# Three products in place of four in the last two interference steps, with VectorE's sums of weights and zero marks

**Profiler page.** The page is one execution under the profiler, slowest core; times in us unless marked ns, Lnnn a source line. Parts: engine busy times, 40 slices in busy tenths (PEclk is TensorE's granted clock), DMA queues, the critical chain, the costliest instruction groups (busy, mean ns, idle before and its releaser), DMA issues.

```text
span 422.9 us, 5621 instructions; the slowest of 8 cores (419.0 to 422.9 us)
## 1 busy us (share of the span) xinstructions
PE 396.3 (94%) x2184; PEld 317.2 (75%) x2184; DVE 285.2 (67%) x436; ACT 282.9 (67%) x436; POOL 25.5 (6%) x30
## 2 busy tenths in 40 slices
PE   0797999799999999999999899999999999999997
PEld 0575667588777867786888687776678888888987
DVE  2568877898898788789584743523666568879721
ACT  3458756899969898787595979798565362322224
POOL 4300000000000000000000000000000025223000
PEclk9989999999999999999999999999999999999999
DMA  8999999999999999999999722220261076740000
GB/s 211 248 354 325 316 337 346 340 346 346 335 341 341 322 341 339 347 338 349 329 339 305 270 102 101 99 101 2 82 219 26 0 259 228 249 160 2 1 2 0
DMA packets 13876, 96.16 MB, mean 227 GB/s; under 512 B 1717, under 2 KB 1734, under 8 KB 2454
## 3 DMA queue, kind: packets, MB, share of 16 engines
q1 hardware_dynamic: 13546, 95.46, 66.9%
q0 software_dynamic: 304, 0.35, 0.4%
HBM read 95.80 MB, written 0.00 MB: 227 GB/s over the span
## 4 chain that ended last, share of the span: by engine, by line
PE 50%; DMA 23%; DVE 14%; ACT 8%; issue 2%; SPq 1%; ACTq 0%; DVEq 0%
DMA raw<-w1r 10%; PE low_banks L1130 9%; DVE w_lo L741 8%; PE high_banks L1246 7%; DMA raw<-w1i 7%; PE low_banks L1116 5%; PE low_banks L1077 5%; ACT w_hi L438 4%; PE high_banks L1077 4%; DMA raw<-w2i 3%; DMA raw<-w2r 3%; PE high_banks L1222 3%; PE low_banks L1222 3%; PE low_banks L1310 2%; DVE hs L782 2%
## 5 line engine op out<-in xcount | busy, mean ns | idle before, releaser
L741 DVE TENSOR_TENSOR w_lo<-raw,w_hi 128x1024 fp32r<-128x1024 f32 x144 | 169.5, 1220 | 62.0 <-ACT w_hi L438 61.8
L438 ACT CAST w_hi<-raw 128x1024 fp32r<-128x1024 f32 x144 | 143.5, 1050 | 42.1 <-DMA raw<-w1r 22.6
L1077 PE MATMUL low_banks<-w_hi,x_hi 128*128 128x512 f32 x64 | 28.1, 439 | 17.3 <-DVE w_lo L741 17.2
L1077 PE MATMUL low_banks<-w_hi,hs 128*128 128x512 f32 x128 | 42.1, 399 | 1.3 <-DVE w_lo L741 1.3
L1077 PE MATMUL high_banks<-w_hi,hs 128*128 128x512 f32 x128 | 41.7, 397 | 0.5 <-DVE w_lo L741 0.5
L1130 PE MATMUL low_banks<-hs,w_hi 128*128 128x512 f32 x128 | 40.5, 397 | 1.4 <-DVE hs L782 1.4
L1077 PEld LDWEIGHTS low_banks<-w_hi,x_hi 128*128 128x128 f32 x64 | 12.8, 200 | 24.3 <-issue 13.0
L1077 PEld LDWEIGHTS low_banks<-w_hi,hs 128*128 128x128 f32 x128 | 24.0, 188 | 8.4 <-DVE w_lo L741 2.5
L1077 PEld LDWEIGHTS high_banks<-w_hi,hs 128*128 128x128 f32 x128 | 24.0, 188 | 7.1 <-issue 1.2
L1130 PEld LDWEIGHTS low_banks<-hs,w_hi 128*128 128x128 f32 x128 | 23.6, 188 | 7.3 <-DVE hs L782 1.8
L1077 PE MATMUL high_banks<-w_hi,x_hi 128*128 128x512 f32 x64 | 26.1, 407 | 2.3 <-DVE w_lo L741 2.3
(11 more groups left out here) (213 smaller groups left out, 691.1 us busy)
## 6 DMA issues: line engine op xcount, KB each, us to landing
raw<-w1r SPq DMA_DIRECT2D x16, 1024.0 KB, 17.2
raw<-w1i SPq DMA_DIRECT2D x16, 1024.0 KB, 14.7
raw<-w2r SPq DMA_DIRECT2D x16, 1024.0 KB, 14.9
raw<-w2i SPq DMA_DIRECT2D x16, 1024.0 KB, 14.8
raw<-w_plain SPq DMA_DIRECT2D x14, 1024.0 KB, 5.2
raw<-w_split SPq DMA_DIRECT2D x8, 1024.0 KB, 13.4
raw<-x SPq DMA_DIRECT2D x1, 1024.0 KB, 13.7
a_sum<-w_plain SPq DMA_DIRECT2D x1, 1024.0 KB, 6.9
```

The costliest lines, as they stand in the source:

```text
L438: act.copy(words(h)[0], unit_raw(u)[:, half * HALF:(half + 1) * HALF]).then_inc(S["w_hi_ready"], 1)
L741: dve.tensor_tensor(lo, unit_raw(u)[:, half * HALF:(half + 1) * HALF], hi, ALU.subtract)\
L1077: mm = pe.matmul(bank(4 * e + c), x[a_][:, k, :], w[b_][:, chunk * 512:(chunk + 1) * 512], start=k + j == 0, stop=k == KT - 1 and j == 2)
```

**Timings so far.**

| | before |
|---|---|
| median time of 3 runs | 423.94 us (423.82 to 424.01) |
| profiled execution: time, span | 424.73 us, 422.9 us |
| PE busy | 396.3 us (94%) |
| DVE busy | 285.2 us (67%) |
| ACT busy | 282.9 us (67%) |
| POOL busy | 25.5 us (6%) |
| mean granted TensorE clock, this core | 0.996 |

**Computes.**

```python
R = einsum('bnd,ned->bne', attn_r, int_Wr) - einsum('bnd,ned->bne', attn_i, int_Wi)
I = einsum('bnd,ned->bne', attn_r, int_Wi) + einsum('bnd,ned->bne', attn_i, int_Wr)
phase = arctan2(Ii * Rj - Ri * Ij, Ri * Rj + Ii * Ij)
f = cos(phase) * strength[..., None]          # B x 4 x 4 x 512
sup_r = einsum('bijd,bjd->bd', f, R)
sup_i = einsum('bijd,bjd->bd', f, I)
...                                           # norm, measurement, layer norm, gelu
h = relu(concatenate([z, r_x], axis=1) @ W_top1 + b_top1)
h = relu(h @ W_top2 + b_top2)
y = h @ W_top3
```

**Change tried.** Steps 6 and 7 use three products like the others. Their sums of weights are made by VectorE behind `interfere(4)` and `interfere(5)`, and their R and I are formed by VectorE; ScalarE's copies of them and the late imaginary parts (`im_late`) go. In step 6 TensorE issues the weighing of the third token's pairs ahead of the third product. VectorE's first four strength products stand ahead of n2 in step 6, the second four behind it. The adding of zero marks for pairs goes from GpSimd to VectorE. The first late top weights get a home of their own and load after step 3, the second load after step 7. Left out of the diff: an indentation and the shape of `neg`.

```diff
@@ -91,7 +91,6 @@
 
 LENGTHS = ((0, 0), (0, 1), (1, 0), (1, 1))
 SUP_AFTER = 2 * N - 2
-FOUR_FROM = 2 * N - 2
 ROOT_AFTER, EXP_AFTER = (2, 1), (2, 2)
 
 BQ_R, BQ_I, BK_R, BK_I, BV_R, BV_I, BO_R, BO_I, POST_G, POST_BE, B_TOP1, TOP_COLS = range(12)
@@ -231,7 +230,7 @@
             shared = sb("shared_product", [P, 2, DH], F32, late)
             with ExitStack() as same:
                 sums_last = sb("w_sums_last", [P, 2, HALF], F32, same)
-                im_late = sb("im_and_minus_im", [P, 2, DT, DH], F32, same)
+                top_first = sb("top_first", [P, DT, D], F32, same)
             sup_t = sb("sup_t", [P, 3, DT, P], F32, late)
             ta = sb("ta", [P, D], F32, late)
             tb = sb("tb", [P, D], F32, late)
@@ -244,12 +243,14 @@
             td = sb("td", [P, D], F32, late)
         yy = prod[:, 0, 0:3, :]
         x_home = sums_mid[:, 0:1, :]
-        top_homes = (a_sum, a_im)
+        top_homes = (top_first, a_im)
 
         def sum_of(s):
 
             if s < 2:
                 return (sup[:, :, :].rearrange("p j c -> p (j c)"), squares[:, :, :, :].rearrange("p h j c -> p (h j c)"))[s]
+            if s >= 6:
+                return (sums_mid[:, 1, :], sum_of(1))[s - 6]
             return sums_mid[:, s - 2, :] if s < 4 else sums_last[:, s - 4, :]
 
         def cols_of(half):
@@ -271,9 +272,9 @@
             h_hi_ready h_lo_ready top_x_done x1_copied x_again_loaded
             s_copied s_turned s_hi_ready s_lo_ready
             proj_done proj_free score_done score_free scored root_ready exp_in exp_ready rows_made blocks_ready
-            spread_done w_made o_made o_copied o_rest o_done a_ready as_ready im_late_ready dve
+            spread_done w_made o_made o_copied o_rest o_done a_ready as_ready dve
             roots_in sum_made shared_done shared_copied products_done ri_ready squared n2_ready y_ready y2_ready diag_made
-            zero_made pz_ready xx_ready pair_w prod_made pairs_added sup_made sup_turned sup_re_t sup_im_t lengths norm_in norm_ready
+            zero_made xx_ready pair_w prod_made pairs_added sup_made sup_turned sup_re_t sup_im_t lengths norm_in norm_ready
             meas_done meas_sq amp_in amp_ready post_done var2_ready std2_ready z2_ready
             z2_turned z2_t_ready topz_done h1_t_ready top2_done h2_t_ready y_done y_ready_out""".split()
         S = {name: sem("s_" + name) for name in names}
@@ -371,7 +372,7 @@
 
             def load_top(m):
 
-                sp.wait_ge(S["products_done"], FOUR_FROM)
+                sp.wait_ge(S["products_done"], 2 * N if m else N)
                 sp.dma_start(top_homes[m].rearrange("p k c -> p (k c)"), w_plain[2 + m]).then_inc(top_loaded[m], 16)
 
             sp.wait_ge(S["bias_zeroed"], 1)
@@ -396,13 +397,8 @@
 
                 half, n = divmod(s, N)
                 at = cols_of(half)
-                first, k = pair_at(n)
                 pool.wait_ge(S["n2_ready"], s + 1)
                 pool.tensor_scalar(zero[:, n, at], cos[:, n, at], TINY, None, ALU.is_equal).then_inc(S["zero_made"], 1)
-                if n:
-                    pool.wait_ge(S["zero_made"], s + 1)
-                    pool.tensor_tensor(pair_zero[:, first:first + k, at], zero[:, 0:n, at],
-                                       zero[:, n:n + 1, at].broadcast_to([P, n, DH]), ALU.add).then_inc(S["pz_ready"], 1)
 
             pool.memset(ident[:, :], 0.0).then_inc(S["ident_step"], 1)
             pool.wait_ge(S["ident_step"], 1)
@@ -562,19 +558,6 @@
                     for j in range(N):
                         act.activation(diag[:, i, j, :], ident[:, :], ACT.Identity,
                                        scale=strength[:, i, j:j + 1]).then_inc(S["diag_made"], 1)
-
-            def imaginary_late(mt):
-
-                src = bank(O_I_BANK[mt]).rearrange("p (g n b) -> p n g b", g=GROUPS, n=N)[:, 2:N]
-                for j, (scale, bias) in enumerate(((1.0, cols[:, BO_I, :]), (-1.0, neg[:, 1, :]))):
-                    act.activation(im_late[:, j, mt, :].rearrange("p (n g b) -> p n g b", n=2, g=GROUPS), src, ACT.Identity,
-                                   bias=bias[:, mt:mt + 1], scale=scale).then_inc(S["im_late_ready"], 1)
-
-            def products_out(s):
-                half, n = divmod(s, N)
-                act.wait_ge(S["products_done"], s + 1)
-                act.copy(ri[:, :, n, cols_of(half)], bank(4 + s % 2).rearrange("p (j c) -> p j c", j=2))\
-                   .then_inc(S["ri_ready"], 1)
 
             def shared_out(s):
                 act.wait_ge(S["shared_done"], s + 1)
@@ -632,8 +615,7 @@
             act.wait_ge(S["cols_loaded"], 16)
             for n in range(N):
                 s_copy(1, n)
-            act.mul(neg[:, 0, :], cols[:, BK_I, :], -1.0).then_inc(S["neg_made"], 1)
-            act.mul(neg[:, 1, :], cols[:, BO_I, :], -1.0).then_inc(S["neg_made"], 1)
+            act.mul(neg[:, :], cols[:, BK_I, :], -1.0).then_inc(S["neg_made"], 1)
             for n in range(N):
                 s_words(1, n)
             ahead = [divmod(h, 2) for h in range(2 * V_I + 2, 2 * SPLIT)]
@@ -644,7 +626,7 @@
                 del ahead[:count]
 
             split_ahead(3)
-            act.wait_ge(S["neg_made"], 2)
+            act.wait_ge(S["neg_made"], 1)
             for ft in range(DT):
                 for idx in range(4):
                     query_key_out(ft, idx)
@@ -681,14 +663,8 @@
 
             act.activation(small[:, 7:8], eps[:, :], ACT.Abs_reciprocal_sqrt).then_inc(S["roots_in"], 1)
             for s in range(2 * N):
-                if s < FOUR_FROM:
-                    shared_out(s)
-                else:
-                    products_out(s)
+                shared_out(s)
                 phasor(s)
-                if s < 2:
-                    for mt in (2 * s, 2 * s + 1):
-                        imaginary_late(mt)
             lengths(0)
             turned(1, (0,))
             for k in range(1, 4):
@@ -892,14 +868,22 @@
                 if t is not None:
                     c.wait(c.k)
                     c.step(dve.tensor_tensor(pairs, *both(cos), ALU.mult))
+                if s is not None and s >= SUP_AFTER:
+                    interfere(s)
+                if s == SUP_AFTER:
+                    a = c.step(dve.tensor_tensor(products, *both(sin), ALU.mult))
+                    terms(0, 0)
                 if s is not None:
                     dve.wait_ge(S["squared"], s + 1)
                     dve.scalar_tensor_tensor(n2, n2, TINY, y, ALU.max, ALU.add).then_inc(S["n2_ready"], 1)
+                if t is not None and s != SUP_AFTER:
+                    a = c.step(dve.tensor_tensor(products, *both(sin), ALU.mult))
                 if t is not None:
-                    a = c.step(dve.tensor_tensor(products, *both(sin), ALU.mult))
+                    dve.wait_ge(S["zero_made"], t + 1)
+                    c.step(dve.tensor_tensor(pair_zero[:, first:first + k, at_t], zero[:, 0:k, at_t],
+                                             zero[:, m:m + 1, at_t].broadcast_to([P, k, DH]), ALU.add))
                 if s == SUP_AFTER:
-                    for part in range(2):
-                        terms(0, part)
+                    terms(0, 1)
                     for part in range(2):
                         add_pairs(0, part)
                     for part in range(2):
@@ -915,7 +899,6 @@
                     b = c.step(dve.scalar_tensor_tensor(y, y2, 3.0, y, ALU.subtract, ALU.mult))
                 if t is not None:
                     c.wait(a)
-                    dve.wait_ge(S["pz_ready"], (N - 1) * half_t + m)
                     for i in range(k):
                         pair = xx[:, first + i, at_t]
                         dve.tensor_tensor(pair, pair, pair_zero[:, first + i, at_t], ALU.add).then_inc(S["xx_ready"], 1)
@@ -1018,8 +1001,10 @@
             sum_weights(4)
             sum_weights(5)
             for s in range(2 * N):
-                if s < FOUR_FROM:
+                if s < SUP_AFTER:
                     interfere(s)
+                if s in (N, N + 1):
+                    sum_weights(s + 2)
                 phasor_and_pairs(s, s - 1 if (s - 1) % N and s else None)
             phasor_and_pairs(None, 2 * N - 1)
 
@@ -1247,29 +1232,11 @@
                     if j:
                         mm.then_inc(S["products_done" if j == 1 else "shared_done"], 1)
 
-            def interfere_by_four(s, of=("re", "im")):
-                half, n = divmod(s, N)
-                at, at_late = slice(n * P, (n + 1) * P), slice((n - 2) * P, (n - 1) * P)
-                w_re, w_im = [t.rearrange("p (k c) -> p k c", k=DT) for t in
-                              (unit_raw(INT + s)[:, 0:HALF], unit_raw(INT + s)[:, HALF:UNIT])]
-                if "re" in of:
-                    pe.wait_ge(*loaded(INT + s))
-                    pe.wait_ge(S["ri_ready"], s - 1)
-                    for part, w in ((0, w_re), (1, w_im)):
-                        for kt in range(DT):
```

(32 more changed lines are left out.)

**Predicted.** It took VectorE's chain, not TensorE's products, to bound the turn of the halves: 423.94 + 0.9 is 424.8, and a little of the clock's price makes 425.0 us, range 423.6 to 426.6.

**After the run.** Slower: a run takes 0.64% more time than it did.

| | before | after |
|---|---|---|
| median time, side by side on one chip, 8 executions each | 424.0 us | 426.78 us |
| ratio, 95% interval | | 1.0064 (1.0051 to 1.0077) |
| profiled execution: time, span | 424.73, 422.9 us | 426.79, 425.0 us |
| PE busy | 396.3 us | 395.2 us |
| DVE busy | 285.2 us | 286.6 us |

The account below looks back on a forecast made before the run.

Parts of the forecast that it names:

- TensorE's products were off the critical path once VectorE had more to do: Last two steps: 3.45 us less TensorE work, but the transposes of sup wait for VectorE; sup whole only 1.8 us earlier.
- VectorE's chain in step 6 and 7: VectorE's steps from interfere(6) near 371.7 put step 7 in `ri` at 382.4, making the late top products 1.4 us late.
- GpSimd's sums of marks slowed VectorE, and what goes with them pays for VectorE's added work: L915 at 1.86 instead of 0.42 us; removing this pays for VectorE's sums of weights and zero marks.
- The part that the order costs: Turn of the halves: late top products 1.4 us late, less the vanished 0.57 us gap at L1278, leaving +0.9 us.
- from there on the chain is as before: From weigh(1,2), the second pair weighing of half 1, on: no further change to the chain expected.
- The clock: TensorE waits of 1.6 and 2.9 us may bring half clock, up to 1.7 us more; chance somewhat under one in two.
- The way to the other side: VectorE's added steps hide behind other waits, the turn of the halves follows TensorE: 1.5 us kept, about 422.4; faster 0.12.

**Why the prediction was right in direction and too small in size.**

**Main cause.** The change is 2.8 us slower (426.78 against 424.0 us) because it takes 3.45 us of products from TensorE at a place where TensorE then waits for VectorE, and the longer of the two waits that this opens, 3.13 us, brings TensorE's clock from 2.4 to 1.2 GHz, on the slowest core for the 5.6 us of work behind it. The late top products and the first measuring products take 8.14 us in place of 5.44, which is 2.70 us. With idle products in both waits and nothing else altered, the kernel took 1.0010 times the time of before (0.9995 to 1.0026); with the shorter wait of 1.65 us left open and the longer filled, 1.0006; with only the shorter filled, 1.0064 (1.0024 to 1.0103), which takes in the whole loss.

**TensorE's products were off the critical path once VectorE had more to do: right.** The forecast counted two groups of eight products less, 3.45 us, but said that the sums behind them wait for VectorE. In the profile after, step 7's products were done near 375.7, and the transposes of sup waited 1.65 us for VectorE's sums. They came 1.91 us earlier behind the first weighing of pairs (17.36 against 19.27), where 1.8 was forecast.

**VectorE's chain in step 6 and 7: right.** The forecast added the rows of before, plus the two forms of R and I (0.80 and 0.88), zero marks and a wait, and had the late top products start 1.4 us later, since they take over the banks that VectorE must first read. Measured from the first weighing of pairs they start 1.38 us later. The listed terms add up to 382.3 where the forecast has 382.4, as the wait in them has no size of its own. TensorE's waits were forecast as 1.6 and 2.9 us and came as 1.65 and 3.13. The view of waits puts the second down to "issue"; only the semaphore in the code and the end of VectorE's row (381.31, with TensorE's start at 381.41) name the releaser.

**GpSimd's sums of marks slowed VectorE, and what goes with them pays for VectorE's added work: right for the marks, worth nothing alone, and not measured for the sums of weights.** A VectorE step that stood at 1.86 us beside GpSimd's addition takes 0.41 without it, for 0.61 us of added marks. The Trainium skill, GPSIMD Engine Reference, section 8 "Key points", says that GpSimd shares its SBUF interfaces with VectorE and contends with VectorE instructions of two SBUF inputs; the rows agree for this step. As the only change to the kernel before, VectorE's adding of the marks gave 0.9999 (0.9990 to 1.0009).

**The part that the order costs, forecast at +0.9 us: too high.** At the second weighing of the new half the kernel with filled waits was 0.81 us late, close to the forecast, but the sentence that from there on the chain is as before failed: a wait of 0.28 us at the second half's transposes took up part of it. There +0.35 us was left, and the ratios of 1.0010 and 1.0006 with the waits filled (+0.4 and +0.3 us) cannot be told from it or from zero.

**The clock, forecast at under one in two times 1.7 us: this is the term that failed, in its chance and its size.** Of the 1.7 us the sum took in only some 0.2 (424.8 to 425.0), and the range ended where the full 1.7 would have put the time. The size was copied from one stretch at the start of the span, 3.4 us long at half clock and full of work. Here the clock fell during the wait, at about 380.3, and came back near 387.1: a stretch of 6.8 us, of which 5.6 us were work, and that cost 2.70 us. The chance was too low too. All eight cores of the change show the slow stretch, with 7.05 to 8.35 us from the start of the late top products to weigh(1,1), where full clock gives 5.44, so between 1.6 and 2.9 us each. On seven of them the stretch lasted 6.8 us; on the one that paid 1.6 it lasted 3.4 us, as at the start of the span. The slowest of the profiled execution, at 425.0 us, paid 2.7; that other one paid 1.6 and still ended at 424.8, as it had come to the late top products 0.8 us later. With the slowest core's full price in place of a share, 424.0 + 0.35 + 2.7 is 427.0, against 426.78 measured. The Trainium skill, TensorE: Matmul & The Clock Gate, in "What's actually happening", describes the two levels, 1.2 GHz for an idle array and 2.4 for a busy one, and says that the number of slow matmuls varies from run to run. This case's rows agree on the levels, with 0.50 granted in the wait; the spread shows here between the cores of one execution, with 1.6 to 2.9 us of loss.

**The way to the other side.** The forecast's case for a faster kernel, about 422.4 us, wanted the turn of the halves to follow TensorE. With the measuring products, which need nothing of the last step, put ahead of the late top products, and ScalarE's copies for them ahead of its squares, the wait shrank from 3.13 to 0.47 us, and the kernel took 0.9965 (0.9951 to 0.9978) of the time of before, 422.33 us. VectorE's work was the same. That this is near the forecast's 422.4 is chance: that figure stood for the change as it was, where the turn of the halves did follow VectorE, and this kernel has an order of work that the forecast did not look at.

**What to carry to other kernels.**

Before products are taken from a TensorE that never idles, ask what it will wait for in their place; a wait like the 3.1 us one here carries the clock's price besides its own, and that price belongs in the sum in full, with its size taken from the work that stands behind the wait and not from one stretch elsewhere. Work that does not need the step in which the slow engine is late belongs in that place; here the order of two blocks of the same work made the difference between 1.0064 and 0.9965 of the time of before, some 4.2 us, more than the products saved. If no useful filler is at hand, idle products in the wait show within one run how much of a loss is the clock's.

**What the runs showed of the hardware that was not expected.**

A wait of 1.65 us alone, between dense products, left the clock at 1.00 on all eight cores; one of 3.13 us brought it to 0.50 on all eight, with or without the other. Between them it was a matter of the core: waits of 1.65 and 0.47 us close together brought two cores of eight to 0.50 and left six at 1.00. In the change the fall came between 0.1 and 3.1 us after the end of the last transposes, depending on the core (2.0 us on the slowest, from 378.28 to 380.3), and the half-clock stretch lasted 6.8 us on seven cores and 3.4 us on one, as the stretch at the start of the span in the kernel before. What it cost depended on how much of it fell on work: 1.6 to 2.9 us. With the long wait filled, the short one was harmless.

In the kernel before, a VectorE step of two SBUF inputs that began inside GpSimd's addition of marks (385.10 to 387.16) took 1.86 us and ended 0.29 us behind it; a shorter addition (369.33 to 370.20) made the same step 0.78 us long, again ending 0.29 us behind it. A two-input step that had begun 0.12 us ahead of the long addition kept its 0.69 us.
